# Handing the softmax rows of a graph-attention layer to the second product by SBUF copies and VectorE block transposes in place of TensorE transposes

### Which function is being tuned?

```python
h = jnp.maximum(_layernorm(x, axis=-1), 0.0)
...
q = sent_embed @ W_q.T + b_q
k = sent_embed @ W_k.T + b_k
v = sent_embed @ W_v.T + b_v
z = scale * (q @ k.T)
spare_z = z * adj_tensor
spare_z = jnp.where(spare_z == 0.0, jnp.asarray(-10000.0, spare_z.dtype), spare_z)
attn = jax.nn.softmax(spare_z, axis=1)
out = attn @ v
return jax.nn.relu(out)
```

### Which lines change?

- The 16 TensorE transposes of each tile are gone. After each quarter of the exponentials a DMA copies that quarter, 128 partitions x 2 KB, into 32 partitions of a block buffer (`P_blk`): row 4i+g goes to partition 32b+i, slot g. VectorE then transposes 32 x 32 blocks, reading every 16th element (`p_blocks`), and ScalarE and VectorE split the result as before, from SBUF and not from PSUM.
- The order of the rows of V that comes of it is made in `v_tile`: its weights are every 16th column of HT, so that it also waits for all tiles of HT.
- The exponential of a row is four instructions with four sums, which VectorE adds.
- Adjacency rows are loaded straight into the probability buffer that the scores overwrite.
- TensorE computes banks 2 and 3 of tile t+1 and banks 0 and 1 of tile t+2 ahead of the products of tile t. The first q group comes before V, and the scores of tile 0 lie among the V tiles.

```diff
-    adj_row = at("adj_row", [P, N], f32, REG_G + 32 * KB)
-    prob = [at("prob0", [P, N], f32, REG_G + 40 * KB), at("prob1", [P, N], f32, REG_G + 56 * KB)]
+    P_blk = at("P_blk", [P, 4, D], f32, REG_G + 32 * KB)
+    P_blk_last = at("P_blk_last", [P, 4, D], f32, REG_G + 16 * KB)
+    prob = [at("prob0", [P, N], f32, REG_G + 56 * KB), at("prob1", [P, N], f32, REG_G + 40 * KB)]
...
+            def blocks(t, j):
+                place = P_blk_last if isinstance(t, int) and t == NT - 1 else P_blk
+                for b in range(4):
+                    sp.wait_ge(prob_ready, NQ * t + b + 1)
+                    sp.dma_start(place[32 * b:32 * b + 32, :, :], prob[j][:, b * D:(b + 1) * D]).then_inc(blk_in[j], 16)
+            def after_blocks(t, j):
+                sp.wait_ge(blk_in[j], 64 * (t // 2 + 1) if isinstance(t, int) else 32 * (t - j) + 64)
+                adj_load(t + 2, j)
...
+            adj_load(0, 0)
             sp.wait_ge(v_done, NT)
-            adj_load(0)
-            sp.dma_start(prob[1][:, :], adj[P:2 * P, :]).then_inc(adj1_in, 16)
-            with sp.Fori(0, NT // 2 - 1) as i:
+            adj_load(1, 1)
+            blocks(0, 0)
+            after_blocks(0, 0)
+            blocks(1, 1)
+            after_blocks(1, 1)
+            rows_out(0, 0)
+            with sp.Fori(1, NT // 2 - 1) as i:
                 for j in range(2):
                     t = 2 * i + j
-                    sp.wait_ge(s_ready, NQ * t + 2 * NQ)
-                    adj_load(t + 2)
-                    out_store(t, j)
-                    x1_load(t + 2, j)
+                    blocks(t, j)
+                    after_blocks(t, j)
+                    rows_out(t - 1, 1 - j)
             for t in range(NT - 2, NT):
-                out_store(t, t % 2)
+                blocks(t, t % 2)
+            for t in range(NT - 3, NT):
+                rows_out(t, t % 2)
...
             def v_tile(t):
-                pe.wait_ge(hT_lo, t + 1)
+                pe.wait_ge(hT_lo, NT)
                 if t < 2:
                     pe.wait_ge(x1_ready, NT - 1 + t)
                 else:
                     pe.wait_ge(vsum_ready, t - 1)
                 for a in range(DT):
-                    rows = slice(t * P, (t + 1) * P)
-                    last = three(Y[t % 2][:, :], HT[:, a, rows], HT[:, DT + a, rows],
+                    hi, lo = (HT[:, a + half, :].rearrange("p (k c) -> p c k", c=NT)[:, t, :] for half in (0, DT))
+                    last = three(Y[t % 2][:, :], hi, lo,
                                  WvT[:, 0, a, :], WvT[:, 1, a, :], a == 0, a == DT - 1)
                 last.then_inc(v_done, 1)
...
                 for a in range(DT):
                     if a >= 2:
                         pe.wait_ge(qt_lo, DT * g + a - 1)
+                    if a == 2 and isinstance(g, int) and g == 0:
+                        transpose_h(NT - 1, 1)
                     for d in range(DT):
                         cols_g = ds(g * D, D)
                         last = three(TB[a % 2][:, :], M_w[:, 0, d, a * P:(a + 1) * P], M_w[:, 1, d, a * P:(a + 1) * P],
-            def transpose_p(j, q):
-                for k in range(QT):
-                    last = nc.tensor.transpose(TB[q % 2][:, k * P:(k + 1) * P],
-                                               prob[j][:, (QT * q + k) * P:(QT * q + k + 1) * P], ident[:, :])
-                last.then_inc(blocks_T, 1)
...
+            def products(t, j):
+                for q in range(NQ):
+                    pe.wait_ge(lo_ready, NQ * t + RING3 + q + 1)
+                    pv(t, j, q)
             def phase3(g, r, first_group, last_group):
                 t, j = QT * g + r, r % 2
-                final = last_group and r == QT - 1
-                if not final:
-                    if r == QT - 1:
-                        pe.wait_ge(qt_lo, DT * g + 2 * DT)
-                    for n in range(NQ - 1):
+                q_next = r == QT - 2 and not last_group
+                if not (last_group and r >= QT - 2):
+                    for n in (2, 3):
                         z_bank(t + 1, (r + 1) % QT, n)
-                pe.wait_ge(prob_ready, t + 1)
-                if not (first_group and r == 0):
-                    pe.wait_ge(lo_ready, NQ * t + RING3)
-                transpose_p(j, 0)
-                transpose_p(j, 1)
-                if not final:
-                    z_bank(t + 1, (r + 1) % QT, NQ - 1)
-                q_next = r == QT - 2 and not last_group
                 if q_next:
-                    pe.wait_ge(lo_ready, NQ * t + RING3 + 2)
                     q_group(g + 1)
+                elif not (last_group and r >= QT - 2):
+                    for n in range(NQ) if last_group and r == QT - 3 else (0, 1):
+                        z_bank(t + 2, (r + 2) % QT, n)
                 if not (first_group and r < 2):
                     pe.wait_ge(relu_ready, t - 1)
-                for q in range(NQ):
-                    pe.wait_ge(lo_ready, NQ * t + RING3 + q + 1)
-                    if q < NQ - 2:
-                        if q_next:
-                            pe.wait_ge(qt_lo, DT * g + 2 * DT - 1 + q)
-                        transpose_p(j, q + 2)
-                    pv(t, j, q)
+                products(t, j)
+                if q_next:
+                    pe.wait_ge(qt_lo, DT * g + 2 * DT)
+                    for n in (0, 1):
+                        z_bank(t + 2, 0, n)
+            pe.wait_ge(hT_lo, QT)
+            q_group(0)
             for t in range(NT):
-                if t == 2:
-                    transpose_h(NT - 1, 1)
-                if t == NT - 2:
-                    q_group(0)
                 v_tile(t)
-            pe.wait_ge(qt_lo, DT)
-            for n in range(NQ):
-                z_bank(0, 0, n)
+                if t == 3:
+                    pe.wait_ge(qt_lo, DT)
+                if 3 <= t < 3 + NQ:
+                    z_bank(0, 0, t - 3)
+            for n in (0, 1):
+                z_bank(1, 1, n)
             pe.wait_ge(v_ready, NT)
             for r in range(QT):
...
+            def p_hi(t, q):
+                act.wait_ge(pt_ready, NQ * t + q + 1)
+                act.wait_ge(ring_used, NQ * t + RING3 + q - 1)
+                nc.scalar.activation(ring_hi[q % 2][:, :, :], P_T[q % 2][:, :, :], ACT.Copy).then_inc(hi_ready, 1)
...
             def exps(t, j):
                 act.wait_ge(nmax_ready, t + 1)
-                nc.scalar.activation(prob[j][:, :], prob[j][:, :], ACT.Exp, bias=nmax[:, j:j + 1],
-                                     accum_out=rowsum[:, j:j + 1]).then_inc(prob_ready, 1)
+                for b in range(NQ):
+                    part = prob[j][:, b * D:(b + 1) * D]
+                    nc.scalar.activation(part, part, ACT.Exp, bias=nmax[:, j:j + 1],
+                                         accum_out=rowsum4[:, NQ * j + b:NQ * j + b + 1]).then_inc(prob_ready, 1)
...
+            def p_blocks(t, q, j):
+                if q == 0:
+                    dve.wait_ge(blk_in[j], 64 * (t // 2 + 1) if isinstance(t, int) else 32 * (t - j) + 64)
+                if not isinstance(t, int) or NQ * t + q >= 2:
+                    dve.wait_ge(hi_ready, NQ * t + RING3 + q - 1)
+                    dve.wait_ge(lo_ready, NQ * t + RING3 + q - 1)
+                place = P_blk_last if isinstance(t, int) and t == NT - 1 else P_blk
+                nc.vector.transpose(P_T[q % 2][:, :, :].rearrange("p c (i g) -> p g c i", g=4),
+                                    place[:, :, :].rearrange("p g (k c) -> p g c k", c=NT)[:, :, QT * q:QT * q + QT, :]).then_inc(pt_ready, 1)
+            def p_lo(t, q):
+                dve.wait_ge(hi_ready, NQ * t + RING3 + q + 1)
+                nc.vector.tensor_tensor(ring_lo[q % 2][:, :, :], P_T[q % 2][:, :, :], ring_hi[q % 2][:, :, :].bitcast(f32),
                                         ALU.subtract).then_inc(lo_ready, 1)
...
+            def row_sum(t, j):
+                dve.wait_ge(prob_ready, NQ * t + NQ)
+                nc.vector.tensor_reduce(rowsum[:, j:j + 1], rowsum4[:, NQ * j:NQ * j + NQ], AX, ALU.add).then_inc(rowsum_ready, 1)
+                dve.wait_ge(rowsum_ready, t + 1)
+                nc.vector.reciprocal(rinv[:, j:j + 1], rowsum[:, j:j + 1]).then_inc(rinv_ready, 1)
             def phase3(g, r, first_group, last_group):
                 t, j = QT * g + r, r % 2
-                final = last_group and r == QT - 1
-                if not (first_group and r == 0) and not final:
+                q_next = r == QT - 2 and not last_group
+                p_blocks(t, 0, j)
+                p_blocks(t, 1, j)
+                p_lo(t, 0)
+                p_blocks(t, 2, j)
+                p_lo(t, 1)
+                p_blocks(t, 3, j)
+                row_sum(t, j)
+                if not (last_group and r >= QT - 2):
+                    score(t + 1, 1 - j, 2)
+                if not (first_group and r == 0):
                     finish(t - 1, 1 - j)
-                if not final:
```

(189 more changed lines are left out.)

### What does the profiler show before the change?

The page is one execution under the profiler, slowest core; times in us unless marked ns, Lnnn a source line. Parts: engine busy times, 40 slices in busy tenths (PEclk is TensorE's granted clock), DMA queues, the critical chain, the costliest instruction groups (busy, mean ns, idle before and its releaser), DMA issues.

```text
span 910.1 us, 11838 instructions
## 1 busy us (share of the span) xinstructions
PE 878.6 (97%) x4150; PEld 731.1 (80%) x4150; DVE 477.2 (52%) x985; ACT 247.2 (27%) x543; POOL 17.3 (2%) x28
## 2 busy tenths in 40 slices
PE   2879999999999999999999999999999999999997
PEld 2778888888888888888888888888888888888886
DVE  6686333335567777777553644244454444344442
ACT  0685322234232222222222122222212222222112
POOL 0110000000000000000000000000000000000000
PEclk9999999999999999999999999999999999999999
DMA  9940002100277777773002122011120122112200
GB/s 355 421 161 1 1 0 92 46 0 0 35 146 143 139 137 139 139 138 82 35 1 92 47 70 70 24 67 59 60 70 24 69 69 69 46 69 70 70 24 23
DMA packets 150898, 75.17 MB, mean 83 GB/s; under 512 B 134864, under 2 KB 134864, under 8 KB 146768
## 3 DMA queue, kind: packets, MB, share of 16 engines
q1 hardware_dynamic: 150864, 74.73, 29.3%
HBM read 66.33 MB, written 8.39 MB: 82 GB/s over the span
## 4 chain that ended last, share of the span: by engine, by line
PE 93%; DMA 3%; SPq 2%; DVE 1%; ACT 1%; issue 0%; DVEq 0%; ACTq 0%
PE bank L220 29%; PE bank L222 29%; PE bank L221 29%; PE bank L469 3%; DMA S<-in_adj 3%; SPq L230 2%; PE bank L317 1%; PE bank L328 1%; PE bank L400 1%; ACT S L565 0%; SPq L232 0%; DVE WvT L986 0%; PE bank L336 0%; PE bank L337 0%; DVE G_lo L825 0%
## 5 line engine op out<-in xcount | busy, mean ns | idle before, releaser
L220 PE MATMUL bank<-G_hi,ring_hi 128*128 128x512 f32 x256 | 100.6, 393 | 4.8 <-DVE G_lo L825 4.8
L220 PE MATMUL bank<-V,ring_hi 128*128 128x512 f32 x256 | 102.8, 401 | 0.0
L220 PE MATMUL bank<-U,ring_hi 128*128 128x512 f32 x256 | 101.3, 396 | 0.2 <-DVE ring_lo L745 0.2
L220 PE MATMUL bank<-HT,q_T 128*128 128x512 f32 x256 | 101.0, 395 | 0.0
L222 PE MATMUL bank<-G_hi,ring_lo 128*128 128x512 f32 x256 | 100.3, 392 | 0.0
L221 PE MATMUL bank<-G_lo,ring_hi 128*128 128x512 f32 x256 | 100.3, 392 | 0.0
L556 ACT ACTIVATE ring_hi<-bank 128x512 fp32r<-128x512 f32 x64 | 36.6, 597 | 234.3 <-PE bank L469 118.2
L222 PE MATMUL bank<-V,ring_lo 128*128 128x512 f32 x256 | 100.1, 391 | 0.0
L222 PE MATMUL bank<-U,ring_lo 128*128 128x512 f32 x256 | 99.9, 390 | 0.0
L222 PE MATMUL bank<-HT,q_T 128*128 128x512 f32 x256 | 99.9, 390 | 0.0
L221 PE MATMUL bank<-V,ring_hi 128*128 128x512 f32 x256 | 99.8, 390 | 0.0
(11 more groups left out here) (128 smaller groups left out, 1389.5 us busy)
## 6 DMA issues: line engine op xcount, KB each, us to landing
S<-in_adj SPq DMA_DIRECT2D x16, 1024.0 KB, 20.6
A_blk<-in_adj SPq DMA_DIRECT2D x64, 256.0 KB, 4.7
adj_row<-in_adj SPq DMA_DIRECT2D x15, 1024.0 KB, 4.8
H<-in_x SPq DMA_DIRECT2D x4, 1024.0 KB, 13.8
x_in<-in_x SPq DMA_DIRECT2D x16, 256.0 KB, 2.6
x_scratch<-x_out SPq DMA_DIRECT2D x16, 256.0 KB, 2.0
x_in<-x_scratch SPq DMA_DIRECT2D x16, 256.0 KB, 2.7
x<-x_out SPq DMA_DIRECT2D x16, 256.0 KB, 2.0
```

Source lines behind the costliest of these rows:

```text
L220: nc.tensor.matmul(pe_out, hi_l, hi_r, start=first, stop=False)
```

### How long did it take before?

| | us |
|---|---|
| Median of 3 runs (lowest to highest) | 911.76 (911.63 to 911.78) |
| The profiled execution, its own time | 911.83 |
| Its span in the profile | 910.1 |
| TensorE busy, matmuls | 878.6 (97%) |
| VectorE busy | 477.2 (52%) |
| ScalarE busy | 247.2 (27%) |
| DMA, mean share of 16 engines | 29% |
| Granted TensorE clock, mean | 0.996 |

### What was expected?

TensorE was taken to bound phase 3 and to stay without waits in the steady tiles. Removing its transposes gave 911.8 - 28 = 884 us, range 878 to 899, with a microsecond or two possible either way at the attention's start or last tile.

### Did it help?

Faster: a run takes 1.4% less time than it did.

| | us |
|---|---|
| Before, median of 4 runs in the same comparison | 911.69 (911.03 to 911.78) |
| After, median of 4 runs | 898.92 (897.76 to 899.87) |
| Ratio | 0.9861, 95% interval 0.9844 to 0.9878 |
| Span of the profiled execution | 897.1 (before 910.1) |
| Granted TensorE clock, mean | 0.994 (before 0.996) |

The kernel is 12.8 us faster, where 28 were forecast: the gain falls short by 15 us, and the median lies at the very edge of the range of 878 to 899.

What follows compares the result with a forecast made beforehand.

Steps and rivals of the forecast that it cites:

- the overlap: Phase 3: copies and the longer score-to-product path, 10 to 13 us, are covered by some 27 us of other TensorE matmuls.
- The term for the transposes: Phase 3: taking each tile's transposes off TensorE saves 1.75 us a tile, 28 us over 16 tiles.
- The doubtful term: V's strided weight loads: if 376 ns, not 188, 192 matmuls lose 28 us (914 us); full loss small chance, partial more.

Runs made afterwards that it cites:

- short copies: Kernel after, with the copies of tiles 1 to 14 moving a quarter of each run (512 B of 2 KB): 893.68 us, ratio 0.9805 to the kernel before.

### Why was the prediction right in its direction and short in its size?

- The main cause: the copies write 32 partitions and take 6.9 us for 256 KB, and they stand in a loop: VectorE transposes the blocks of a tile and scores the next one, ScalarE takes the exponentials, and VectorE, which works its list in order, waits for the copies of that tile. A turn of the loop takes 21 to 22 us a tile, as long as TensorE's own 21.8, so it can't make up a delay. With the same bytes copied to 128 partitions the copies landed in 2.3 us, a turn was as short as 17.2 us, and the kernel took 889.4 us instead of 898.9. With another order of VectorE's and ScalarE's work in the first tile of the attention besides, it took 884.3 us; that order without the wide copies won nothing. The two together recover 14.6 of the 15 us by which the forecast was missed (28 us forecast, 12.8 measured). Both kernels leave out the block order of the probabilities, so they show the cause and are no remedy.
- The step that failed is the overlap: "Maximum, exponentials, copy, transpose and split should need 10 to 13" us, against 27 us between scores and products, so that the copies and the longer path would be covered, but for "a microsecond or two" at the start. The tiles that make q were given no cost at all. From the maximum to the first split it took about 14 us in a steady tile, not far off. The error was to hold that against the 27 us that TensorE's order leaves. VectorE waits for a tile's copies in its list, and the scores of the next tile stand behind that wait. So what counts is the time of one turn of the loop, not the time from a score to its product: VectorE was busy only 15 of 22 us in a steady tile, and yet its loop had no time to spare, as it waited 43.9 us in all for copies. The forecast that TensorE has no waits in the steady tiles came true to about 0.1 us a tile, but only because a turn there takes hardly longer than TensorE's work.
- Where the loss showed: 8.0 us in the first tile of the attention (a wait of 5.75 us, then matmuls 0.43 us apart at the lower clock), 5.9 us where q is made for the next tiles, 2.3 us in the tiles after. Taking away the wait in the first tile alone, by order, won nothing (899.6 us): it came back one tile later with 5.78 us. Beside copies to 128 partitions the same order won 5.1 us.
- The term for the transposes was right and a little small. The forecast took 28 us from the chain's pieces (1.75 us a tile). By the spacing of the starts a tile of 23.65 us holds 96 matmuls of 0.227 us and about 1.9 us of the rest, 30 us in all; the 12.8 us won and the 18 us of waits and slower V matmuls counted in the trace make 31.
- The doubtful term, V's weights at every 16th element, was named as the strongest way to lose, up to 28 us. The load did grow, from 188 to 300 ns, but the spacing of the matmuls only from 227 to 237 ns: 1.9 us. With contiguous reads, for these weights and for VectorE's transposes, the spacing was 227 again and the kernel took 896.9 us. The rule of the Trainium skill (SBUF — State Buffer, Door 1) that reads which cross to a new 16-byte line pay a penalty agrees with the longer load. But that load, longer than the spacing by some 70 ns, cost 10 ns a matmul, so pricing it as length less spacing was wrong. This was the only larger loss that the forecast named. That 898.9 us lies just inside the range of 878 to 899, by a loss that stands elsewhere, is luck.
- VectorE's transposes took 1106 ns and not the 707 of the stage before. The forecast allowed for twice the length in VectorE's busy time, which was right (15 us a tile), but not in the loop, where it adds to each turn: 1.6 us at most, an estimate from 4 x 0.4 us. Reading every 16th element is not the cause, for with 32 neighbouring elements they still took 1085 ns. The cause stays open, and so does what shorter transposes would have won, since no run shortened them.

### What carries over to other kernels?

When a change moves work to engines with room, follow one item round the whole loop, from an engine's wait through the transfer and back to the work that stands behind that wait in the same list, and hold the turn against the bottleneck's time for one item: an engine at two thirds of its time can set the pace. Price an on-chip copy by a row with the same number of destination partitions, not by bytes alone. The profile before had a row that pointed this way: 256 KB from the adjacency matrix to 32 partitions (`A_blk<-in_adj`, though in runs of 128 B) landed in 4.7 us, 256 KB of x to 128 partitions in 2.6. When a wait is removed by order and comes back one item later, the loop behind it is the limit.

### What did the runs show of the hardware that was not expected?

- Copies within SBUF of 256 KB in 2 KB runs, four in a row at the pace of the exponentials: 6.9 us from issue to landing to 32 partitions, 2.3 us to 128 (medians).
- Weight loads of 300 ns, at a stride of 64 bytes, beside matmuls that start 237 ns apart.
- A VectorE transpose of 128x512 that reads runs of 128 neighbouring elements and writes in steps of four took 1085 ns, one that reads and writes contiguously 707.
- After TensorE sat idle for 5.75 us (and also for 3.54 us) its matmuls started 0.43 us apart, at 1.2 GHz, the lower of the two clock levels, for 3 to 4 us; with short copies and with the other order alone, after idle times of 4.87 and 5.78 us, it lasted about 6 us. After idle times of 1.6 us at the q matmuls they did not slow down.
